# Sixty products that nobody reads, on TensorE, between the sort and the table of a two-layer graph network

**Profile.** How to read it: one execution, slowest core, us unless ns; L and a number is a source line. 1 busy time by engine, 2 the same in 40 slices (tenths; PEclk the granted TensorE clock), 3 DMA queues, 4 the chain that set the end, 5 groups by cost and what they waited for, 6 DMA issues and landing times.

```text
span 2584.6 us, 54438 instructions
## 1 busy us (share of the span) xinstructions
PE 2329.2 (90%) x17917; PEld 2064.8 (80%) x17917; DVE 1236.3 (48%) x2916; ACT 422.3 (16%) x1553; POOL 1839.9 (71%) x1913
## 2 busy tenths in 40 slices
PE   3688888499999999999999978999999999999998
PEld 1588887498888888888888868888888888888887
DVE  6799998554344444444444436333333333333332
ACT  2476776001111111111111100000000000000000
POOL 2077777677777777777777747777777777777775
PEclk9698999699999999999999989999999999999999
DMA  5322321478888888888888858787887888777886
GB/s 147 126 90 81 93 79 41 106 231 267 265 259 259 262 269 258 260 261 267 260 259 262 265 182 218 246 248 247 251 253 246 246 251 254 246 246 248 251 252 186
DMA packets 218030, 564.67 MB, mean 218 GB/s; under 512 B 41843, under 2 KB 55112, under 8 KB 217978
## 3 DMA queue, kind: packets, MB, share of 16 engines
q0 software_dynamic: 138592, 431.99, 55.7%
q1 hardware_dynamic: 68234, 121.11, 13.7%
q10 hardware_dynamic: 11152, 10.88, 1.3%
HBM read 499.47 MB, written 53.47 MB: 214 GB/s over the span
## 4 chain that ended last, share of the span: by engine, by line
PE 44%; POOL 18%; issue 15%; DMA 11%; DVE 9%; ACT 1%; DVEq 1%; POOLq 0%; SPq 0%; ACTq 0%
PE bank L780 30%; POOL row_ring L607 15%; DMA row_ring<-hidden,staged_index 10%; PE bank L820 9%; POOL sorted_units L593 3%; PE bank L737 2%; PE bank L797 1%; DVE work L1069 1%; DVE hid L1146 1%; DVE work L1075 1%; DVE stats L913 1%; DMA wt<-in_w 1%; DVE acc L935 1%; DVE row_ring L1045 1%; ACT work L1379 1%
## 5 line engine op out<-in xcount | busy, mean ns | idle before, releaser
L607 POOL DMA_INDIRECT row_ring<-hidden,staged_index x1644 | 1561.8, 950 | 531.9 <-issue 463.5
L780 PEld LDWEIGHTS bank<-work,row_ring 128*128 128x128 f32 x13152 | 1516.2, 193 | 171.2 <-issue 119.7
L780 PE MATMUL bank<-work,row_ring 128*128 128x128 f32 x13152 | 1552.0, 278 | 96.6 <-DMA row_ring<-hidden,staged_index 77.5
L1124 DVE TENSOR_SCALAR work<-iota,local_row,weight 128x128 f32<-128x128 f32 x1644 | 600.3, 370 | 1164.5 <-PE bank L780 1159.3
L593 POOL DMA_INDIRECT sorted_units<-row_ring,dest_now x221 | 264.6, 1197 | 175.7 <-ACT dest_now L1369 110.4
L820 PE MATMUL bank<-wt,hid 128*128 128x512 f32 (+1 forms) x784 | 358.9, 601 | 17.7 <-DVE hid L1146 17.1
L1418 ACT COPY staged_index<-row_index 128x4 int32 (+1 forms) x412 | 78.1, 191 | 1503.7 <-PE bank L780 1502.2
L820 PEld LDWEIGHTS bank<-wt,hid 128*128 128x128 f32 (+1 forms) x784 | 141.0, 190 | 169.7 <-issue 155.4
L737 PE MATMUL bank<-work 125*128 125x104 f32 x1700 | 225.9, 292 | 37.5 <-ACT work L1379 21.6
L737 PEld LDWEIGHTS bank<-work 125*128 125x128 f32 x1700 | 213.2, 205 | 40.6 <-DVE work L1075 23.2
L1379 ACT ACTIVATE work<-work,row_ring 125x52 f32<-125x52 f32 x850 | 203.7, 324 | 82.4 <-DVE work L1069 82.4
(11 more groups left out here) (137 smaller groups left out, 603.0 us busy)
## 6 DMA issues: line engine op xcount, KB each, us to landing
row_ring<-hidden,staged_index POOLq DMA_INDIRECT x1644, 4.1
xin<-in_x SPq DMA_DIRECT2D x96, 256.0 KB, 3.4
hidden<-hid SPq DMA_DIRECT2D x96, 256.0 KB, 3.0
xin<-hidden SPq DMA_DIRECT2D x96, 256.0 KB, 5.1
x<-xin SPq DMA_DIRECT2D x48, 256.0 KB
xin<-x SPq DMA_DIRECT2D x48, 256.0 KB, 4.7
out<-xin SPq DMA_DIRECT2D x48, 256.0 KB, 3.6
acc<-zeros ACTq DMA_DIRECT2D x17, 625.0 KB
```

The costliest lines, as they stand in the source:

```text
L607: g.indirect_dma_start(rows[j][:], None, hidden_dram[ly.n], bass.IndirectOffsetOnAxis(ap=staged_index[:, j:j + 1], axis=0))\
L780: done = mm(at[:, q * P:(q + 1) * P], rows[j][:, q * P:(q + 1) * P], sel[:, j, :], start=(first and (last or q == 0)), stop=(last and (fir ...
L1124: v.tensor_scalar(sel[:, j, :], iota[:], local_row[:, bass.ds(c, 1)], weight[:, bass.ds(c, 1)], ALU.is_equal, ALU.mult).then_inc(ly.sel_re ...
```

**Starting point.**

| what | value |
| --- | --- |
| median of 3 runs | 2587.33 us (2584.3 to 2588.59) |
| profiled execution's own time | 2586.62 us |
| its span in the trace | 2584.6 us |
| TensorE matmul busy | 2329.2 us (90%) |
| GpSimd busy | 1839.9 us (71%) |
| VectorE busy | 1236.3 us (48%) |
| ScalarE busy | 422.3 us (16%) |
| DMA moved | 564.67 MB, mean 218 GB/s |

**Task.**

```python
h = jnp.maximum(_layernorm(x), 0.0)
agg = segment_sum(h[dst] * edge_weight[:, None], src, num_segments=6250)
x = x + jnp.einsum('nd,od->no', agg, W0)
h = jnp.maximum(_layernorm(x), 0.0)
msgs = (h @ W1)[dst] * edge_weight[:, None]
x = x + relu(segment_sum(msgs, src, num_segments=6250))
```

**Modification.** After the last permutation of the sort TensorE waits until ScalarE has copied out the last block and its destinations, and then runs a loop of 15 rounds with four products each. Each product takes the 128 x 128 identity and 512 columns of the first layer's weight, in float32, and writes bank 7 of PSUM, which nobody reads before it is overwritten. The transposes of the table follow in program order.

```diff
+IDLE_ROUNDS = 15
...
             sort_step(BLOCKS, 1, last=True)
 
 
+            pe.wait_ge(units_out, 2 * BLOCKS)
+            with pe.Fori(0, IDLE_ROUNDS):
+                for _ in range(4):
+                    mm(bank[7][:], ident[:], wt[0][:, 0, :], start=True, stop=True)
+
             for half in range(TCHUNKS // P // 4):
                 pe.wait_ge(rows_loaded[half], 16 * 4)
```

**Estimate beforehand.** It took GpSimd's scatters to bound the kernel where the change acts. Products ending past the gap +25.0 us, loop turns +1, faster clock -0.6: about +25 us, or 2612 us, range 2607 to 2618.

**Effect.** Slower: a run takes 0.74% more time than it did.

The changed kernel takes 2606.64 us (median of 4 runs, 2601.9 to 2610.34) against 2587.68 us of the kernel before (4 runs, 2584.3 to 2588.59): a ratio of 1.0074, 95% interval 1.006 to 1.0088, or 19.0 us slower. The span of its trace is 2604.3 us, 19.7 more than before.

What follows compares the result with a forecast made beforehand.

Steps and rivals of the forecast that it cites:

- The direction and the mechanism: Loop ahead of the table's transposes: products outlast TensorE's gap, delaying unpacking and first gather; slower, chance 0.95.
- A float32 product is two matmul instructions: TensorE's weight products of line 820: 392 in the code, 784 matmuls in the trace, so two instructions each.
- strongest rival: TensorE's loop: one instruction of 0.46 us a product, sixty end at 475 us inside the gap; 2586 us, faster 0.02.
- The cost of one product: TensorE's loop: four line 820 products took 3.70 us, so 0.925 us each and 55.5 us for sixty.
- The turns of the loop: TensorE's loop: its 15 turns add 0 to 5 us, likely 1.
- Both ends of the gap: TensorE's idle time: ScalarE's last copy ends at 447.23 us, transposes could start at 477.70 us, leaving 30.5 us.
- The clock: TensorE's eight transposes, 1.99 us at half clock, take half when it stays up; unpacking starts some 0.6 us sooner.
- A late start is not caught up: GpSimd's gathers after the unpacking: 1644 take 2055 us of the 2102 us left, so a delay stays.

**Why the prediction was wrong.**

**The cause of the measured 19.0 us.** TensorE's loop of 60 products lasts 51.6 us, and the gap that it was put into, from ScalarE's last copy of the sort to the first transpose, lasted 30.5 and 34.7 us in two traces of the kernel before. The transposes of the table stand behind the loop in TensorE's program, the unpacking stands behind the transposes, and the first gather behind the unpacking. In the traces of before and after the first gather moved from 482.65 to 500.56 us and the span grew from 2584.6 to 2604.3 us. With 36 products, which end about when the gap does, the kernel took 2586.89 us, as before; with 120 it took 2653.3 us; with the transposes held for 50.95 us by a wait and no products at all, 2603.18 us. The run without products thus shows that delay of the transposes makes 15.5 of the 19.0 us; that it makes the rest too is likely, as its hold was 0.74 us shorter and the intervals overlap, but that is not shown.

**The direction and the mechanism were right; the time was too high.** The prediction was 2612 us with a range from 2607; measured were 2606.64. It forecast 25 us more, and it was 19.0.

**A float32 product is two matmul instructions.** Right. The prediction read it from a count of 784 where the code has 392 products; the loop has 120 matmuls in the trace. Its strongest rival, one instruction of 0.46 us a product and a loop inside the gap, is gone with that.

**The cost of one product: the term that failed.** The prediction took a group of 8 matmuls that lasted 3.70 us from the first start to the last end, divided by 4, and got 0.925 us a product, 55.5 us for sixty. In the loop, from the first start to the start of the transposes, sixty took 496.12 - 444.55 = 51.57 us, 0.859 us a product. That is 3.9 us less than forecast. Two things in the group of 8 are paid once in a run of 120 matmuls. First, its duration holds all of its last matmul, 592 ns, though the next matmul started before that was over, at 607.96 us where the group ended at 608.12. Taking it off, (3.70 - 0.592) / 7 = 0.444 us an instruction, would have given 53.3 us. Second, the first interval in the group was longer than the others. Its first three matmuls, each from a timeline of the kernel before cut to it:

```profile
604.42 0.70 PE L820 MATMUL bank<-wt,hid 128*128 128x512 f32 x1 [0.28 <-DVE hid L1146]
604.96 0.59 PE L820 MATMUL bank<-wt,hid 128*128 128x512 f32 x1
605.39 0.59 PE L820 MATMUL bank<-wt,hid 128*128 128x512 f32 x1
```

The second started 0.54 us after the first, the third 0.43 us after the second. In the loop the first interval was 0.50 us and all the others 0.43 us, which 120 times gives the measured 51.6 us.

Two pages of the Trainium skill bear on this. The page "FP8 and Floating Point Precision" of the Trainium skill, section "TensorE Precision Notes", says that true float32 takes four passes through the array. The page "TensorE: Matmul & The Clock Gate" of the Trainium skill, section "Back-to-back issue gap", gives N / 2.4 + 2.5 ns as the spacing of an isolated matmul at the full clock, and about 131 ns as the sustained spacing for 512 columns. An estimate from four passes at the first figure is 4 x 215.8 = 863 ns a product, or 51.8 us for sixty; at the second it is 524 ns, or 31.4 us. The trace agrees with the first by its 859 ns and not with the second, although the products stood in a long run.

**The turns of the loop.** The prediction added 1 us for them, with 0 to 5 possible, and had no row for it. They cost nothing: thirty turns and 240 matmuls took 103.07 us, the same 0.859 us a product as fifteen turns.

**Both ends of the gap were taken from one execution.** The prediction let the loop start at 447.23 us, where ScalarE's last copy ended in the one trace of before. In seven traces (two of before, two of the changed kernel, one each with 36 products, with 120 and with the idle hold) that copy ended between 436.5 and 447.2 us, 443.8 on average, and the last scatter between 467.5 and 475.3 us, 471.7 on average, against 473.1 in the trace of before. The copy comes before the changed part can act, and two traces of the unchanged kernel differ by 6.3 us in it. The last scatter falls into the loop, but it followed the copy by 25.9 or 30.0 us in the three traces without products and by 25.8 to 25.9 or 30.9 to 31.0 us in the four with them. The one trace that the prediction read has the shorter of the two gaps, 30.5 us against 34.7. On the averages the transposes would start at 471.7 + 4.6 = 476.3 us before and at 443.8 + 51.7 = 495.5 us after. That is 19.2 us, less 0.5 for the clock 18.7; measured were 19.0. That they meet so closely is partly luck: from the spread of the seven traces the average gap is uncertain by about 1 us, an estimate. The averages account for some 2 us of the miss, the price of a product for 4, the turns for 1; their sum of 7 us is as near as this goes to the miss of 6.

**The clock.** The prediction gave 0.6 us to faster transposes and nothing more. Measured: the first gather follows the first transpose by 4.95 and 4.94 us in two traces of before and 4.94 us with the idle hold, and by 4.44 or 4.45 us in all four traces with products, so 0.5 us. The granted clock was 1.00 through the transposes, but TensorE then stood idle for 6.67 us ahead of its first chunk, and the window from 500 to 510 us shows 0.51, so the first sums were again below the full clock.

The section "What's actually happening" of the page "TensorE: Matmul & The Clock Gate" of the Trainium skill says that half rate is the default and activity lifts it. The traces agree: 0.50 in the idle gap before, 1.00 in the same gap with products.

**A late start is not caught up.** Right. From the first gather to the end of the span it took 2101.9 and 2105.1 us in two traces of before, 2103.7 and 2106.3 us in two of the changed kernel, and 2102.4 us in the one with the idle hold. The trace with 120 products took 2108.4 us; whether the few microseconds more there are chance was not settled.

**What to carry to other kernels.**

Before filler work goes into an engine's gap, price it by the spacing of the instruction's starts in a long run, not by the duration of one instruction or of a short group; count instructions, not calls; and leave a margin for both ends of the gap, which here moved by several microseconds from one execution to the next. What stood behind the filler in the same engine's program paid for every microsecond that it ran over. What the warm clock gave back here, half a microsecond, came from the transposes; nothing more shows behind the next idle stretch.

**What the runs showed of the hardware that was not expected.**

- In one program the same step of a sort with several engines ended at 447.23 us in one execution and at 440.92 us in another, while the device times of the whole were 2586.62 and 2587.67 us. The time from the last copy to the end of the last scatter took one of two values in the seven traces: 25.8 to 25.9 us in four, 30.0 to 31.0 us in three. Why is open.
- TensorE ran a loop of eight matmuls and eight weight loads a turn with no gap at the turns, over fifteen and over thirty turns. The weight loads, 0.19 us with 0.24 us between them, hid fully behind matmuls that started every 0.43 us.
